# Third attention: where VectorE takes a turned tile, and in which step TensorE turns it

**Profile.** One profiled execution on the slowest core, in us unless ns is written; L12 is line 12 of the kernel. 1 busy time (PEld: TensorE's weight loads), 2 busy tenths in 40 slices (PEclk: granted clock), 3 DMA queues, 4 the chain that ended last, 5 costly groups with the idle time before them and its releaser, 6 DMA issues. The chain is left out here.

```text
span 2689.1 us, 53835 instructions
## 1 busy us (share of the span) xinstructions
PE 2465.2 (92%) x19554; PEld 1718.4 (64%) x19554; DVE 1728.8 (64%) x3372; ACT 1488.3 (55%) x3294; POOL 1355.9 (50%) x917
## 2 busy tenths in 40 slices
PE   6889999979999999999999999999599698989886
PEld 4567777746777777777777777777365343434443
DVE  4345667557877877877877787877213565555446
ACT  2235544445556566556566555565112577777895
POOL 0025655435666766666666666666101375757400
PEclk8889999999999999999999999999699799999999
DMA  4212232230001000010000000003201000000100
GB/s 157 78 54 83 89 94 73 71 123 1 16 17 45 17 17 9 9 45 16 17 17 16 30 17 17 17 1 126 102 10 58 19 20 15 20 15 20 50 4 16
DMA packets 42466, 108.77 MB, mean 40 GB/s; under 512 B 5044, under 2 KB 26040, under 8 KB 37048
## 3 DMA queue, kind: packets, MB, share of 16 engines
q1 hardware_dynamic: 40424, 102.41, 11.3%
q0 software_dynamic: 768, 2.10, 0.2%
q10 hardware_dynamic: 1008, 0.79, 0.1%
HBM read 99.91 MB, written 4.98 MB: 39 GB/s over the span
## 5 line engine op out<-in xcount | busy, mean ns | idle before, releaser
L1212 POOL TENSOR_TENSOR xn<-xn,l_p 128x512 f32<-128x512 f32 (+1 forms) x400 | 634.7, 1587 | 178.0 <-ACT l_p L1254 161.3
L2205 ACT ACTIVATE l_p<-psum 128x1024 f32<-128x1024 f32 x416 | 399.4, 1034 | 101.0 <-PE psum L2334 98.1
L1340 DVE TENSOR_TENSOR l_plo<-l_p,l_phi 128x512 fp32r<-128x512 f32 (+1 forms) x464 | 405.4, 875 | 63.1 <-ACT l_p L1254 41.1
L1253 ACT ACTIVATE l_phi<-psum 128x512 fp32r<-128x512 f32 (+1 forms) x464 | 279.4, 602 | 219.2 <-PE psum L447 139.8
L1389 DVE TENSOR_REDUCE l_mx<-psum 128x1 f32<-128x512 f32 (+2 forms) x512 | 306.2, 618 | 35.8 <-PE psum L1553 35.2
L2182 POOL TENSOR_TENSOR l_rs<-l_ms,half_power 128x32 f32<-128x32 f32 x45 | 247.5, 5500 | 122.8 <-DVE l_ms L2230 122.8
L2347 PE MATMUL psum<-l_p,l_vs 64*32 64x256 f32 x6656 | 260.5, 378 | 26.9 <-issue 21.6
L1254 ACT ACTIVATE l_p<-psum 128x512 f32<-128x512 f32 (+1 forms) x464 | 281.4, 606 | 0.0
L1483 PE MATMUL psum<-l_m,l_ones 128*128 128x512 f32 (+1 forms) x464 | 232.7, 502 | 0.0
L1572 PE MATMUL psum<-l_w,l_ctx 128*128 128x256 f32 (+1 forms) x832 | 217.0, 383 | 10.0 <-ACT l_qa L1271 6.2
L1553 PE MATMUL psum<-l_kThi,l_qThi 128*128 128x512 f32 (+2 forms) x512 | 199.4, 427 | 5.1 <-DVE l_mx L1389 2.3
(11 more groups left out here) (380 smaller groups left out, 5180.2 us busy)
## 6 DMA issues: line engine op xcount, KB each, us to landing
w_stage<-in_L_w_dram SPq DMA_DIRECT2D x76, 384.0 KB, 3.1
l_w<-in_L_w_qkv_dram SPq DMA_DIRECT2D x16, 1024.0 KB, 4.9
l_ct<-in_ctx_tiles_dram SPq DMA_DIRECT2D x52, 128.0 KB
c_T<-in_ctx_T_dram SPq DMA_DIRECT2D x4, 1601.0 KB
l_ctx<-in_ctx_T_dram SPq DMA_DIRECT2D x4, 1601.0 KB, 6.9
c_N<-in_ctx_dram SPq DMA_DIRECT2D x4, 1536.0 KB
s_wg<-in_L_gate_dram SPq DMA_DIRECT2D x4, 1024.0 KB, 11.8
s_wu<-in_L_up_dram SPq DMA_DIRECT2D x4, 1024.0 KB, 13.8
```

The costliest lines, as they stand in the source:

```text
L1212: g_.tensor_tensor(l2_acc[k][0:r, :], first[0:r, :], l2_p[c % 3][0:r, :], ALU.add)\
L1253: act.activation(l2_phi[c % 3][0:r, :], src, ACT.Exp).then_inc(l2_e, 1)
L1340: v.tensor_tensor(l2_plo[c % 3][0:r, :], l2_p[c % 3][0:r, :], l2_phi[c % 3][0:r, :].bitcast(F32), ALU.subtract)\
L2205: act.activation(l3_p[ring(odd, c)][:, :], psum[:, (c % 2) * 2 * BANK:(c % 2 + 1) * 2 * BANK], ACT.Exp, scale=float(D3) ** -0.5).then_inc( ...
```

**Starting point.**

| what | value |
|---|---|
| time, median of 3 runs | 2695.54 us (2695.38 to 2700.11) |
| the profiled execution | 2690.88 us, span 2689.1 us |
| TensorE, ScalarE, VectorE busy, of the span | 92%, 55%, 64% |
| TensorE busy in 2310 to 2380 us | 64.47 us of 70, clock 1.00 |
| ScalarE busy in 2310 to 2380 us | 52.42 us of 70 |

**Computes.**

```python
def _L3_xattn_ref(x, context, Wq, Wk, Wv):
    ...
    q = x @ Wq.T
    k_raw = context @ Wk.T
    v_raw = context @ Wv.T
    ...
    q = _rmsnorm(q)
    k = _rmsnorm(k)
    scale = HEAD_DIM ** (-0.5)
    scores = jnp.einsum('bhnd,bhmd->bhnm', q, k) * scale
    attn = jax.nn.softmax(scores, axis=-1)
    out = jnp.einsum('bhnm,bhmd->bhnd', attn, v)
    return out.transpose(0, 2, 1, 3).reshape(b, n, NHEADS * HEAD_DIM)

x = x + _L3_xattn_ref(_layernorm(x, axis=-1), ctx_2048, L3_xattn_Wq, L3_xattn_Wk, L3_xattn_Wv)
```

**Change tried.** A tile's turn moves by one step, from step 14 + 6q to step 15 + 6q. Step 15 + 6q also has the second half of a projection for tiles up to q = 12 of the schedule, and in a step TensorE turns before it projects. VectorE takes the turned tile in the step after the turn, behind `gather` and ahead of `add_out`; before, it took it as the last piece of work in the turn's own step.

```diff
-        FIRST_HALF, SECOND_HALF, SQUARES, POWER, PAIRS, TURN = (beside(at) for at in (0, 3, 4, 5, 12, 14))
+        FIRST_HALF, SECOND_HALF, SQUARES, POWER, PAIRS, TURN = (beside(at) for at in (0, 3, 4, 5, 12, 15))
...
                 if j == 0 and done[0] >= 0:
                     gather(*done)
+                if new is not None and s - 1 in TURN:
+                    turned(new, TURN[s - 1])
                 if j == OUT_AT and done[0] >= 0:
                     add_out(*done)
...
                         squares(new, SQUARES[s])
                     if s in PAIRS:
                         pairs(new, PAIRS[s])
-                    if s in TURN:
-                        turned(new, TURN[s])
```

**Outcome.** The kernel needs nearly the same time, 0.37% less.

The changed kernel takes 2687.45 us (median of 6 runs, 2684.37 to 2689.75) against 2697.25 us of the kernel before beside it (6 runs, 2695.38 to 2700.11). The ratio is 0.9963, with a 95% interval of 0.995 to 0.9975: faster by 7 to 13 us.

What follows compares the result with a forecast made beforehand. The prediction took TensorE to set the pace where the change acts, with some plain steps waiting for ScalarE. Its terms summed to about +0.4 us per batch, +1.2 us in three batches: 2696.5 us, range 2690 to 2702.

Steps and rivals of the forecast that it cites:

- These two savings: Turns of steps 92 and 80, moved to 93 and 81: about -1.5 us and -0.8 us per batch.
- The two losses: Turn of step 14 moved to output's step 15, +1.0 us; last turn moved to 99, next scores wait longer, +0.95 us.
- the turn's price ahead of a projection: Turn in a projection's step still costs 0.55 to 0.68 us: +0.14 us in about seven of fifteen turns, +1.0 us per batch.
- the saving beside group starts and outputs: Gather of step 39 no longer behind a tile's copy, one more group start covered by step 51's turn: together -0.3 us.
- The slower side that the prediction named: Turn ahead of a projection costs full 0.68 us, nearly every six steps lose 0.25 us: 3.3 us per batch; chance 0.20.

**Why the prediction was wrong.**

The prediction was 2696.5 us, no measurable change; the kernel became 7 to 13 us faster.

**The main cause of the outcome.** In the kernel before, two of the fifteen tile turns of a batch (one every 6 of its 104 steps) met a group's output (one every 13 steps); both use PSUM bank 7, which VectorE empties. The turn of step 92 put four copies of queries (2.8 us) ahead of the output of step 93, and TensorE waited 2.2 us; the turn of step 80 waited 0.9 us behind the output of its own step for the addition. Moved by a step, the two save 1.41 and 0.92 us per batch; the first saves less than its 2.2 us, as the turn now waits 0.9 us for the addition of the output of step 93. Moving only these two gave a ratio of 0.9975 to the time before (0.9966 to 0.9985), and moving all others but them gave 1.0 (0.999 to 1.0009).

**Right.** These two savings were predicted as 1.5 and 0.8 us. The two losses were foreseen too: the first turn came to stand in an output's step (+1.0 us said, 0.74 measured), and the last one a step nearer to the next batch's first scores (+0.95 said, 1.01 measured).

**Wrong: the turn's price ahead of a projection.** The prediction held that a turn moved into a projection's step still costs 0.55 to 0.68 us while the step that it leaves waits for ScalarE, and counted +0.14 us in seven turns, +1.0 us per batch. The turn costs 0.41 us there, because turn and projection share one stop of the weight loads (0.41 us idle, which each had for itself before); in five of the seven the move is neutral to 0.03 us, and in the other two it saves 0.11 and 0.14 us. The term measured -0.3 us.

**Wrong: the saving beside group starts and outputs.** Said was -0.3 us for the gather of step 39 that no longer stands behind a copy and for one more group start, of step 52, covered by the turn of step 51. The second didn't come: steps 50 to 53 took the same time to 0.02 us, since the projection covered that gather already. But steps 38 and 39 became 0.65 us shorter, and so did steps for which the prediction had no term: 26 and 27 by 0.26 us, 68 and 69 by 0.45 us. At these places a plain step follows a delay or an output's transposes and does not wait for ScalarE, so there the turn had filled no idle time; it cost 0.71 us at step 26, and 0.45 us a step later. At step 68 it also began late, behind the addition of the output of step 67 (weight loads idle for 0.59 us instead of 0.41). Together -1.4 us instead of -0.3 us.

The sum per batch was thus -2.2 us instead of +0.4 us, and 1.3 and 1.1 us of the difference are these two terms. The savings of the thirteen other turns, which the prediction missed (1.7 us), pay for the two losses (1.75 us), and that is why moving them alone brings nothing.

**The slower side that the prediction named**, about 2705 us, needed the full price of the turn ahead of a projection, 0.68 us, in nearly every six steps. It was 0.41 us in nine of these steps and 0.45 us in step 27; steps 15, 39 and 81 also hold a wait for an addition or a gather.

**Open.** The traces show 7.3 us less in the stage, the medians 9.8 us with an interval of 7 to 13 us. The wait of 2.2 us is sometimes followed by a slow clock, which costs about 1.0 us more each time. The profiled execution of before shows none in its three batches; how often it happened in the executions that were only timed, no run shows.

**What to carry to other kernels.**

Before a piece of work is moved in a periodic schedule, list every place where its period meets the other period on a shared bank or engine: here two meetings, of fifteen turns, made the whole net difference, and the gains and losses of the thirteen other turns cancelled. Count a piece's price by what stands next to it: in these traces a 128*128 piece behind 64*32 products had a stop of the weight loads of its own (0.41 us), and behind another 128*128 piece that stop was already paid. In VectorE's queue, what frees the busiest engine belongs ahead: here the gather ahead of a tile's copy; how much that is worth depends on what else covers the wait (1.07 us with the turns at their old steps, 0.3 us at the new ones). The two turns moved saved 1.8 us per batch and the copy's place alone 1.07 us in another step; an estimate from these two is 2.9 us together, more than the 2.2 us of the full change, but no run here has just these two.

**What the runs showed of the hardware that was not expected.**

A wait of 2.2 us on TensorE, of the output of step 93 for the query copies, was followed by half the clock (a granted clock of 0.50, the level of 1.2 GHz) in some batches and not in others. It was in three of three with only VectorE's copy put behind the gather, in two of three with all turns moved but those of steps 80 and 92, and in none of three in the kernel before. The windows around the wait and behind it, of the kernel with only the copy's place changed (start and end, length, busy us of PE, PEld, DVE, ACT, POOL, then granted clock, DMA share, GB/s):

```profile
2384.00:2387.00 3.00, 0.80 (x25) 0.29 (x17) 2.73 (x5) 1.04 (x2) 1.90 (x3) 0.94 0.00 0
2387.00:2390.00 3.00, 3.00 (x50) 1.44 (x58) 2.11 (x6) 1.54 (x2) 0.00 (x0) 0.50 0.00 0
```

and of the kernel before at the same place, where TensorE was as idle (0.84 us busy in 3) and the clock stayed:

```profile
2386.00:2389.00 3.00, 0.84 (x26) 0.30 (x24) 2.74 (x5) 1.17 (x2) 2.02 (x3) 1.00 0.03 5
2389.00:2392.00 3.00, 2.83 (x82) 1.38 (x90) 2.11 (x6) 2.14 (x3) 0.00 (x0) 1.00 0.00 0
```

So a wait that is removed can be worth more than its length, here 2.4 us for 2.2 us: in the second batch steps 92 to 97 took 8.14 us with the wait alone, 9.11 us with the wait and the slow clock (only the copy's place changed, 5.01 + 4.10), and 6.73 us in the changed kernel, which has neither.

The Trainium skill's page "TensorE: Matmul & The Clock Gate", section "What's actually happening", says that a monitor gates TensorE's clock between two levels by how busy the engine has been recently. The granted clocks of 0.50 and 1.00 in the windows agree as to two levels. Why it fell behind some of these waits and not behind others that left TensorE as idle, no run here shows.
